# Causal attention scores: one mask product at the start of each bank, and two banks' score products in alternate row halves

## The chip, the cores and the metric

The kernel runs on all 8 cores of one Trainium2 chip, each core on its own two of the 16 batch rows, with no exchange between cores. The metric is device time in microseconds of the slowest core. Its TensorE (PE) multiplies, VectorE (DVE), ScalarE (ACT) and GpSimd (POOL) work beside it, and SyncE (SP) issues the transfers.

## The reference, cut to what matters

A two-layer decoder over x (16 x 256 x 128) with a context (16 x 1601 x 128). Layer 0: a Toeplitz convolution, cross attention over 1601 keys, and an FFN whose inputs and weights are rounded to FP4 in blocks of 16. Layer 1: a linear recurrence, the causal attention of this case, and a tanh layer. The causal attention has 16 heads of 8 channels, 256 queries and 256 keys (the first 256 rows of the context, since the key positions beyond the last query are masked for every query):

```python
qp = qp / jnp.sqrt(jnp.asarray(D, qp.dtype))
scores = jnp.einsum('bhqd,bhkd->bhqk', qp, kp)
causal = jnp.tril(jnp.ones((Sq, Sk), dtype=bool))
scores = jnp.where(causal[None, None, :, :], scores, -jnp.inf)
attn = jax.nn.softmax(scores, axis=-1)
out = jnp.einsum('bhqk,bhkd->bhqd', attn, vp)
```

## The kernel before, in words

Three stages follow each other: `stage_first`, `stage_cross` (the cross attention, with the FFN and recurrence of the core's batch row 0 woven in) and `stage_late`. The change touches `stage_late` alone, which runs from about 285 us to the end.

**The causal attention.** The 16 heads of a batch row n form 4 groups q of 4 heads. The heads are stacked in pairs: rows 0 to 63 of the stacks `Ks`, `Qu`, `Qs` hold one head of a pair and rows 64 to 127 the other, each as 8 slots of 8 channels (bf16 parts whose products sum to the precise score). So a score product has 64 contraction rows, in half o = 0 or 1. For each group:

- CMAX (n, q, j), j = 0 to 3: scores with the queries on the partitions, from which DVE takes the negated row maxima (L1678). Items j < 2 are the first 128 queries against the first 128 keys, for the halves o = 0 and 1; j = 2, 3 are the last 128 queries against all 256 keys.
- POOL splits the maxima into bf16 parts in the queries' spare slots (L1723 to L1729) after the fourth CMAX; CSHIFT transposes these queries (four products, L1383), and ACT copies them to `Qs` (L1567).
- CEXP (n, q, j): scores less the maximum, keys on the partitions; ACT takes Exp of them into `pT` (L1575). j < 2: first 128 keys, all 256 queries; j = 2, 3: last 128 keys, last 128 queries.
- CVALUE: 16 products of values and `pT` into one of two accumulators (L1486, L1488); CDEN: the sum of the exponentials, spread by a product (L1492), inverted by ACT, applied by POOL (n = 0) or DVE (n = 1); COUT: the output projection, 4 fp32 products (8 passes in the trace, L1496).

**The masked bank.** Each CMAX or CEXP item fills one PSUM bank. `masked` (L1387 on) writes it with four products: for each of its two heads i, a score product (L1393, 64 rows, 128 or 256 columns), and after it a mask product (L1396: the identity times a 128x128 mask of 0 and -1e30, 128 rows, 128 columns) which adds to the diagonal block. There are 64 such banks on a core: 2 batch rows x 4 groups x 8, and so 128 score products and 128 mask products. Half of the banks have 256-column score products, half 128-column ones.

**What sets the order.** `late_order` is a list of items written out by hand, and every engine goes through it in that order. Each item that writes a bank takes the next of a ring of 5 banks, and PE first waits until the reader of the item five before has let go (`late.freed`). Batch row 1's FFN and recurrence (XQUANT and HQUANT are ten steps on DVE each; GATE, UP, HQT, DOWN, MEAN, VARIANCE, RIN, ROUT) are woven between the causal groups of batch row 0; batch row 1's causal attention comes last, nearly alone. At seven items PE makes dummy products first, `keep_warm` (L1759), which read and write nothing that is used: 8 of 512 columns before CSHIFT (0, 0), 4 before GATE (1, 0), 3 before HQT (1, 0), 2 before RIN 1, 4 before QNATC 1, 4 before QSTACKA 1, 3 before VARIANCE (1, FINISH).

Of the kernel before, what the change touches and what calls it, by code (L numbers as in the profile page):

```python
# [19 lines left out]
P = 128  # L20
NCORES = 8
ROWS, L, E = 16, 256, 128
# [4 lines left out]
KCH = 512  # L27
# [593 lines left out]
BY_QUERY, BY_KEY = range(2)  # L621
# [9 lines left out]

QSTEPS = Quantizer.STEPS
NOT_ON_ACT = ("UP", "DOWN", "ROUT", "CMAX", "COUT", "XAPPLY", "XQUANT", "HQUANT", "KSTACK", "KREST", "QSTACKB")
WITHOUT_PE = ("XNORM", "XAPPLY", "XQUANT", "SIGMOID", "HQUANT", "KREST")


# [570 lines left out]
def late_order():  # L1207


    tops = lambda q: [("CMAX", (0, q, j)) for j in range(4)]  # L1210
    exps = lambda q: [("CSHIFT", (0, q))] + [("CEXP", (0, q, j)) for j in range(4)]
    tokens, hidden, gates, down = token_items(1), hidden_items(1), gate_items(1), down_items(1)
    causal = causal_items(1)
    out = tokens[0:1] + [("CVAL", 1)] + tops(0) + tokens[1:3]
    out += woven(tokens[3:], exps(0)) + tops(1)[0:2]
    out += gates[0:5] + tops(1)[2:] + tops(2)[0:1] + gates[5:] + tops(2)[1:] + [("CVALUE", (0, 0))]
    out += woven(hidden[0:8], exps(1) + exps(2)) + hidden[8:]
    centre, variance, r_in, r_out = recurrence_items(1)
    out += down[0:3] + tops(3)[0:2] + down[3:] + [centre] + tops(3)[2:] + [variance, ("CVALUE", (0, 1)), ("CDEN", (0, 0))]
    out += exps(3)[0:1] + [r_in] + exps(3)[1:3] + [r_out] + exps(3)[3:]  # L1220
    centre, variance, natural, *stacks = query_items(1)
    out += [centre, ("CVALUE", (0, 2)), variance, ("CDEN", (0, 1)), natural, ("CVALUE", (0, 3)), ("CDEN", (0, 2))]
    out += stacks + [("CDEN", (0, 3))]
    out += causal[0:8] + [("COUT", 0)] + causal[8:17] + norm_items(0, FINISH)[0:1] + causal[17:24] + norm_items(0, FINISH)[1:] + causal[24:]
    return out + norm_items(1, FINISH) + [(kind, n) for kind in ("FINAL", "TOKENS") for n in range(B)]


class Late:
# [141 lines left out]
    def pe(self, pe, kind, key, out):  # L1370
        mm, tr = self.nc.tensor.matmul, self.nc.tensor.transpose
# [12 lines left out]
                             src[:, k, h:h + 2, :].rearrange("p h r -> p (h r)"), identb)  # L1384
            return ins

        def masked(mask, diagonal, q, o, lhs, lhs_cols, rhs, rhs_cols):  # L1387


            w = rhs_cols.stop - rhs_cols.start  # L1390
            rows = slice(64 * o, 64 * o + 64)
            for i in range(2):
                mm(out[:, w * i:w * i + w], lhs[rows, 2 * q + i, lhs_cols], rhs[rows, 2 * q + i, rhs_cols],  # L1393
                   start=True, stop=False, skip_group_check=True)
                c = w * i + diagonal
                ins = mm(out[:, c:c + P], identb, self.masks[:, mask, :], start=False, stop=True, skip_group_check=True)  # L1396
            return ins

        if kind == "WEIGHT":
            pe.wait_ge(self.weights.quantised, 2 if key < 2 else 4)  # L1400
# [32 lines left out]
        elif kind == "VARIANCE":  # L1433
            pe.wait_ge(self.squared, at["MEAN", key])
            ins = mm(out[:, 0:L], cm[:, C_MEAN, :], self.sq[n][:, :], start=True, stop=True)  # L1435
        elif kind == "RIN":
            pe.wait_ge(self.normed, at["VARIANCE", (n, RECUR)])
            ins = mm(out[:, 0:L], wt[:, BW, :], self.y[n][:, :], start=True, stop=True)
        elif kind == "ROUT":
            pe.wait_ge(self.scanned, at["RIN", n])  # L1440
            ins = mm(out[:, 0:L], wt[:, CW, :], self.y[n][:, :], start=True, stop=True)
        elif kind in ("KNAT", "CVAL"):
            for k in range(TPC):
                ins = mm(out[:, tile(k)], g.ctxT[n][:, tile(k)], wt[:, K1 if kind == "KNAT" else V1, :], start=True, stop=True)
        elif kind == "KSTACK":
            pe.wait_ge(self.set_up, self.set_ups(0))
            pe.wait_ge(self.k_copies, 2 * at["KNAT", n])
            pe.wait_ge(self.k_split, at["KNAT", n])
            ins = turn(self.Kn[n], 4 * rest[0], 4)
        elif kind == "QNATC":  # L1450
            pe.wait_ge(self.normed, at["VARIANCE", (n, CAUSAL)])
            for k in range(TPC):
                ins = mm(out[:, tile(k)], self.y[n][:, tile(k)], wt[:, Q1, :], start=True, stop=True)
        elif kind in ("QSTACKA", "QSTACKB"):
            pe.wait_ge(self.q_split, 5 * at["QNATC", n])
            pe.wait_ge(self.set_up, self.set_ups(n))
            ins = turn(self.Qn[n], 4 * int(kind == "QSTACKB"), 4)
        elif kind == "CMAX":
            q, j = rest
            pe.wait_ge(*((self.q_in_a, at["QSTACKA", n]) if q < 2 else (self.q_in_b, at["QSTACKB", n])))  # L1460
            pe.wait_ge(self.k_in, at["KSTACK", (n, q // 2)])

            if j < 2:
                ins = masked(BY_QUERY, 0, q, j, self.Qu[n], slice(0, P), self.Ks[n], slice(0, P))
            else:
                ins = masked(BY_QUERY, P, q, j - 2, self.Qu[n], slice(P, L), self.Ks[n], slice(0, L))
        elif kind == "CSHIFT":
            pe.wait_ge(self.shift_split, 4 * self.group[n, rest[0]] + 4)
            ins = turn(self.Qn[n], 2 * rest[0], 2)
        elif kind == "CEXP":  # L1470
            q, j = rest
            pe.wait_ge(self.shifted, at["CSHIFT", (n, q)])

            if j < 2:
                ins = masked(BY_KEY, 0, q, j, self.Ks[n], slice(0, P), self.Qs[n], slice(0, L))
            else:
                ins = masked(BY_KEY, 0, q, j - 2, self.Ks[n], slice(P, L), self.Qs[n], slice(P, L))
        elif kind == "CVALUE":
            q, i = rest[0], at["CVALUE", key] - 1
            pe.wait_ge(self.exped, at["CEXP", (n, q, 3)])  # L1480
            pe.wait_ge(self.v_in, at["CVAL", n])
            self.values_out(pe, self.acc_out, i - 1)
            acc, p = self.acc[i % 2], self.pT[i % 2]
            for h in range(4):
                row = slice(32 * h, 32 * h + HD + 1)
                mm(acc[row, 0:L], self.v9[n][:, 0, 4 * q + h, :], p[:, h % 2, L * (h // 2):L * (h // 2) + L], start=True, stop=False,  # L1486
                   skip_group_check=True)
                ins = mm(acc[row, P:L], self.v9[n][:, 1, 4 * q + h, :], p[:, 2, tile(2 * (h % 2) + h // 2)],  # L1488
                         start=False, stop=True, skip_group_check=True)
        elif kind == "CDEN":  # L1490
            self.values_out(pe, self.acc_out, at["CVALUE", key])
            ins = mm(out[:, 0:L], cm[:, C_DEN, :], self.accS[n][:, rest[0], :], start=True, stop=True)  # L1492
        elif kind == "COUT":
            for q in range(QGROUPS):
                pe.wait_ge(self.out_norm[n], q + 1)
                ins = mm(out[:, 0:L], g.wp1[:, q, :], self.accS[n][:, q, :], start=(q == 0), stop=(q == QGROUPS - 1))  # L1496
        elif kind == "FINAL":
            pe.wait_ge(self.normed, at["VARIANCE", (n, FINISH)])
            ins = mm(out[:, 0:L], g.w123[:, :], self.y[n][:, :], start=True, stop=True)
        elif kind == "TOKENS":  # L1500
            pe.wait_ge(self.last_added, at["FINAL", n])
            for k in range(TPC):
                ins = tr(out[:, tile(k)], x[:, tile(k)], ident)
        ins.then_inc(self.made, 1)

    def act(self, act, kind, key, bank):
# [62 lines left out]
        elif kind == "CEXP":  # L1569
            q, j = rest  # L1570
            i = at["CVALUE", (n, q)] - 1
            if j == 0 and i >= 2:
                act.wait_ge(self.made, self.place[self.values[i - 2]])
            dst, w = (self.pT[i % 2][:, j, :], KCH) if j < 2 else (self.pT[i % 2][:, 2, L * (j - 2):L * (j - 1)], L)
# [163 lines left out]
def stage_late(nc, g, late, order):  # L1738

    with ExitStack() as ctx:  # L1740
# [12 lines left out]
        with nc.Block() as block:  # L1753
            @block.tensor
            def _(pe):
# [4 lines left out]
                                         start=True, stop=True)  # L1760

                for kind, key in order:
                    if kind in WITHOUT_PE:
                        continue
                    if (kind, key) == late.values[0]:
                        pe.wait_ge(acc_zeroed, 2)
                    keep_warm(WAITS.get((kind, key), 0))
                    if kind != "CVALUE":
                        i = where[kind, key] - len(ring)
                        if i >= 0:  # L1770

                            last = users[i]
                            pe.wait_ge(late.freed[last[0]], late.at[last])
                    late.pe(pe, kind, key, bank(kind, key) if kind != "CVALUE" else None)

            @block.scalar
            def _(act):
# [107 lines left out]
```

## Time and profile before

| | us |
|---|---|
| median of 3 runs (406.4 to 410.12) | 409.94 |
| profiled execution | 411.86 |
| its span on the slowest core, core 1 | 410.3 |
| spans of its 8 cores | 402.4 to 410.3 |
| PE busy in the span | 364.6 (89%) |
| DVE, ACT, POOL busy in the span | 239.2, 219.4, 79.4 |
| mean granted PE clock of its 8 cores, of full speed | 0.875 to 0.895 |

A row of the page's costliest groups reads: line, engine, operation, written tile <- read tiles, shapes, count | busy us, mean ns of one | idle of the engine just before them and who ended most of it. A row of a timeline reads: start and length in us, engine, line, operation, tiles, shapes, count, and in brackets the idle time before it and who ended it. Matmuls overlap in the pipe: the price of one in a stream is the distance from its start to the next start, not its length. A row of a table of windows gives the busy time (and instructions) of each engine in a stretch, and the granted PE clock: 1.00 is 2.4 GHz, 0.50 is 1.2 GHz.

### The profile page before, as it was taken

The page shows a single profiled execution, that of the slowest core. Times are in us where ns is not written, and L with a number is a line of the kernel's source. Part 1 is how long each engine was busy: PE and PEld are TensorE (multiplying, and loading weights), DVE is VectorE, ACT ScalarE, POOL GpSimd, SP SyncE. Part 2 cuts the span into 40 slices and gives each one's busy share as a digit, 9 for nine tenths or more (in the row PEclk, how much of TensorE's full clock was granted, in tenths as well). Part 3 has the DMA queues.
Part 4 walks back from the last instruction along what each step waited for, and adds up shares of the span by engine and source line. Part 5 has one row for each costly group of instructions (what it writes and reads, how often), then busy time and mean ns, then how long its engine had stood idle before and what let it go on. Part 6 is the DMA issues. An engine that isn't in the chain of part 4 may idle for free. (4 is left out here: it accounts for less than half of the span.)

```text
span 410.3 us, 9587 instructions; the slowest of 8 cores (402.4 to 410.3 us)
## 1 busy us (share of the span) xinstructions
PE 364.6 (89%) x3082; PEld 172.8 (42%) x3082; DVE 239.2 (58%) x581; ACT 219.4 (53%) x358; POOL 79.4 (19%) x150
## 2 busy tenths in 40 slices
PE   7579796699999899999988998998998998999794
PEld 2247664335433333334433333435354545543342
DVE  0656553667798788898699799324539122422021
ACT  1183243453277678787667786894243246033344
POOL 4074045164000020000306025001001011200000
PEclk9689898899999999999999999999568569665568
DMA  6994222101222100000000000000000000000000
GB/s 179 322 306 129 90 107 104 79 2 37 84 106 107 74 2 2 2 2 2 0 2 4 2 2 2 2 2 2 1 0 2 1 2 0 2 2 2 0 2 26
DMA packets 6672, 18.37 MB, mean 45 GB/s; under 512 B 912, under 2 KB 2912, under 8 KB 6624
## 3 DMA queue, kind: packets, MB, share of 16 engines
q1 hardware_dynamic: 6128, 17.59, 12.5%
q8 instruction: 28, 0.46, 0.5%
q10 hardware_dynamic: 496, 0.16, 0.2%
q14 instruction: 20, 0.16, 0.1%
HBM read 15.84 MB, written 1.90 MB: 43 GB/s over the span
## 5 line engine op out<-in xcount | busy, mean ns | idle before, releaser
L1101 DVE TENSOR_REDUCE mpart<-ring 128x1 f32<-128x401 f32 x256 | 134.6, 570 | 24.9 <-PE ring L894 23.1
L1059 ACT ACTIVATE pT<-sT 128x1024 f32<-128x1024 f32 (+1 forms) x104 | 104.7, 1023 | 19.4 <-PE sT L910 17.7
L894 PE MATMUL ring<-Kst,Qu 64*128 64x401 f16 x256 | 76.0, 336 | 4.7 <-DVE mpart L1101 3.2
L925 PE MATMUL acc<-pT,v 128*9 128x256 f32 (+1 forms) x832 | 64.2, 381 | 0.0
L894 PEld LDWEIGHTS ring<-Kst,Qu 64*128 64x128 bf16 x256 | 22.6, 93 | 61.0 <-issue 55.6
L910 PE MATMUL sT<-Qs,Kst 64*128 64x256 bf16 (+1 forms) x416 | 45.9, 272 | 0.1
L1396 PE MATMUL lring<-l_masks,identb 128*128 128x128 bf16 x128 | 34.0, 266 | 0.0
L1678 DVE TENSOR_REDUCE c_nmax<-lring 128x2 f32<-128x256 f32 (+1 forms) x32 | 17.5, 556 | 27.2 <-PE lring L1396 27.0
L1393 PE MATMUL lring<-Qs,Kst 64*128 64x256 bf16 (+1 forms) x64 | 20.2, 315 | 6.2 <-ACT Qs L1567 6.2
L1575 ACT ACTIVATE Kst<-lring 128x512 f32<-128x512 f32 (+1 forms) x32 | 15.7, 490 | 18.5 <-PE lring L1396 18.4
L910 PEld LDWEIGHTS sT<-Qs,Kst 64*128 64x128 f16 (+1 forms) x416 | 17.2, 95 | 12.6 <-issue 8.9
L925 PEld LDWEIGHTS acc<-pT,v 128*9 128x9 f32 (+1 forms) x832 | 12.5, 88 | 22.7 <-issue 22.4
L483 DVE SCALAR_TENSOR_TENSOR vs<-pv,tscale,bvb 128x256 f32<-128x256 f32 x32 | 13.9, 476 | 12.4 <-PE pv L307 12.4
L1396 PEld LDWEIGHTS lring<-l_masks,identb 128*128 128x128 bf16 x128 | 13.0, 101 | 18.0 <-issue 8.7
L1393 PE MATMUL lring<-Kst,Qu 64*128 64x128 bf16 (+1 forms) x64 | 18.8, 293 | 0.5 <-ACT Qu L1560 0.5
L424 ACT ACTIVATE vs<-vs 128x1024 f32<-128x1024 f32 x8 | 8.5, 1057 | 19.3 <-DVE vs L483 19.3
L1154 POOL TENSOR_TENSOR accS<-accS,rinv 128x256 f32<-128x256 f32 x8 | 5.8, 726 | 66.0 <-ACT rinv L1043 66.0
L307 PE MATMUL pv<-wvc,xcols 128*128 128x256 f32 x64 | 17.3, 408 | 0.5 <-DVE vs L483 0.5
L1567 ACT COPY Qs<-lring 128x512 bf16<-128x512 bf16 x8 | 4.6, 581 | 23.6 <-PE lring L1383 23.6
L881 PE MATMUL acc<-identb 128*128 128x256 bf16 x69 | 14.7, 279 | 0.0
L447 DVE BATCH_NORM_STATS2 st<-xnat 128x6 f32<-128x128 f32 x36 | 7.3, 279 | 12.2 <-DMA xnat<-in_x_rows_dram 12.2
L1638 DVE TENSOR_TENSOR l_y<-l_y,l_nrs 128x256 f32<-128x256 f32 x6 | 2.6, 426 | 20.0 <-ACT l_nrs L1551 20.0
(342 smaller groups left out, 514.4 us busy)
## 6 DMA issues: line engine op xcount, KB each, us to landing
Kst<-kscr SPq DMA_DIRECT2D x32, 200.1 KB
xnat<-in_x_rows_dram SPq DMA_DIRECT2D x4, 512.0 KB, 12.3
xcols<-in_x_cols_dram SPq DMA_DIRECT2D x4, 512.0 KB, 13.3
ctxT<-in_ctx_cols_dram SPq DMA_DIRECT2D x2, 800.5 KB, 11.0
kscr<-khl SPq DMA_DIRECT2D x4, 400.2 KB
wt<-in_weights_dram SPq DMA_DIRECT2D x1, 576.0 KB, 15.2
cm<-in_const_mats_dram SPq DMA_DIRECT2D x1, 512.0 KB, 13.5
wp<-in_wp_dram SPq DMA_DIRECT2D x2, 256.0 KB, 10.5
```

The costliest lines, as they stand in the source:

```text
L307: ins = nc.tensor.matmul(pv[:, m % 2, k, :], xcols[:, 2 * m + k, :], wvc[:, :], start=True, stop=True)
L483: ins = v.scalar_tensor_tensor(out=vs[:, m // 2 % VSB, t % 4, :], in0=pv[:, m % 2, k, :], scalar=scale[:, t:t + 1], in1=bvb[:, :], op0=ALU ...
L881: mm(acc[:, L:2 * L], g.identb[:, :], g.identb[:, :].unsqueeze(1).broadcast_to([P, 2, P]), start=True, stop=True, skip_group_check=True)
L894: mm(bank("UNIT", n)[:, 0:UCOL], Qu[b][64 * o:64 * o + 64, 2 * q + i, P * half:P * half + P], keys.Kst[b][64 * o:64 * o + 64, 2 * q + i, 4 ...
L910: ins = mm(sT[s % 2][0:r, o, L * i:L * i + L], keys.Kst[b][64 * o:64 * o + 64, 2 * q + i, P * kt:P * kt + r], Qs[b][64 * o:64 * o + 64, 2 ...
L925: ins = mm(acc[32 * i:32 * i + HD + 1, 0:L], keys.v9[b][0:r, kt, 4 * q + i, :], pT[s % PBUF][0:r, i % 2, L * (i // 2):L * (i // 2) + L], s ...
L1059: activation(pT[s % PBUF][0:r, :, :], sT[s % 2][0:r, :, :], ACT.Exp).then_inc(exp_done, 1)
L1101: v.tensor_reduce(mpart[gr % 2][:, half, 2 * i + o, c:c + 1], bank("UNIT", n)[:, 0:UCOL], AX.X, ALU.max)\
L1393: mm(out[:, w * i:w * i + w], lhs[rows, 2 * q + i, lhs_cols], rhs[rows, 2 * q + i, rhs_cols], start=True, stop=False, skip_group_check=True)
L1396: ins = mm(out[:, c:c + P], identb, self.masks[:, mask, :], start=False, stop=True, skip_group_check=True)
L1575: activation(dst, src[:, 0:w], ACT.Exp).then_inc(self.exped, 1)
L1678: v.tensor_reduce(dst, src[:, 0:w].rearrange("p (i k) -> p i k", i=2), AX.X, ALU.max, negate=True).then_inc(self.maxed, 1)
```

## The change

`start_with_mask` fills the start of each bank with one product: the identity times the mask, broadcast to both heads' diagonal blocks (256 columns, `start=True`). The score products then add to it (`start=False`); where the mask product didn't write, they overwrite. Two items j and j + 1 (the two row halves of the same rows and columns) are now made as one: PE waits for both banks of the ring, makes both mask products, waits for the stacks, and then makes the four score products in the order i = 0 o = 0, i = 0 o = 1, i = 1 o = 0, i = 1 o = 1, so that neighbours read different row halves and write different banks. The mask products stand ahead of the waits on the query and key stacks (CMAX) and on the shifted queries (CEXP). The two banks are signalled by the last score product of each half. CEXP's two pairs change places: the last 128 keys (128 columns a head) come first, the 256-column pair second, and the `pT` slices follow. `late_order` keeps pairs together: one CMAX item moves ahead of the SIGMOID items of batch row 1, and the weaving takes CEXP by pairs.

```diff
-        def masked(mask, diagonal, q, o, lhs, lhs_cols, rhs, rhs_cols):
...
-            for i in range(2):
-                mm(out[:, w * i:w * i + w], lhs[rows, 2 * q + i, lhs_cols], rhs[rows, 2 * q + i, rhs_cols],
-                   start=True, stop=False, skip_group_check=True)
-                c = w * i + diagonal
-                ins = mm(out[:, c:c + P], identb, self.masks[:, mask, :], start=False, stop=True, skip_group_check=True)
+        def start_with_mask(o, mask, w, diagonal):
+            part = out[o][:, 0:2 * w].rearrange("p (i c) -> p i c", i=2)[:, :, diagonal:diagonal + P]
+            mm(part, identb, self.masks[:, mask, :].unsqueeze(1).broadcast_to([P, 2, P]), start=True, stop=False,
+               skip_group_check=True)
+
+        def scores(q, lhs, lhs_cols, rhs, rhs_cols):
             w = rhs_cols.stop - rhs_cols.start
+            last = [None, None]
+            for i in range(2):
+                for o in range(2):
+                    rows = slice(64 * o, 64 * o + 64)
+                    last[o] = mm(out[o][:, w * i:w * i + w], lhs[rows, 2 * q + i, lhs_cols], rhs[rows, 2 * q + i, rhs_cols],
+                                 start=False, stop=True, skip_group_check=True)
+            return last
...
         elif kind == "CEXP":
             q, j = rest
+            for o in range(2):
+                start_with_mask(o, BY_KEY, P if j == 0 else L, 0)
             pe.wait_ge(self.shifted, at["CSHIFT", (n, q)])
-            if j < 2:
-                ins = masked(BY_KEY, 0, q, j, self.Ks[n], slice(0, P), self.Qs[n], slice(0, L))
+            if j == 0:
+                both_made(scores(q, self.Ks[n], slice(P, L), self.Qs[n], slice(P, L)))
             else:
-                ins = masked(BY_KEY, 0, q, j - 2, self.Ks[n], slice(P, L), self.Qs[n], slice(P, L))
+                both_made(scores(q, self.Ks[n], slice(0, P), self.Qs[n], slice(0, L)))
+            return
...
-    out += gates[0:5] + tops(1)[2:] + tops(2)[0:1] + gates[5:] + tops(2)[1:] + [("CVALUE", (0, 0))]
+    out += gates[0:5] + tops(1)[2:] + tops(2)[0:2] + gates[5:] + tops(2)[2:] + [("CVALUE", (0, 0))]
...
+                    keys = [key] if kind not in PAIRED else [key, key[0:2] + (key[2] + 1,)]
                     if kind != "CVALUE":
-                        i = where[kind, key] - len(ring)
-                        if i >= 0:
-                            last = users[i]
-                            pe.wait_ge(late.freed[last[0]], late.at[last])
+                        for k in keys:
+                            i = where[kind, k] - len(ring)
+                            if i >= 0:
+                                last = users[i]
+                                pe.wait_ge(late.freed[last[0]], late.at[last])
```

## Rows read from the trace of the kernel before

**Rows 1.** The page's first part: busy time of each engine.

```profile
PE 364.6 (89%) x3082; PEld 172.8 (42%) x3082; DVE 239.2 (58%) x581; ACT 219.4 (53%) x358; POOL 79.4 (19%) x150
```

**Rows 2.** Windows of core 1: PE, PEld, DVE, ACT, POOL, clock, DMA share, GB/s.

```profile
285.80:410.30 124.50, 110.03 (x548) 54.12 (x546) 41.34 (x108) 44.83 (x101) 10.36 (x36) 0.67 0.01 3
...
287.40:304.40 17.00, 16.18 (x55) 7.53 (x55) 6.80 (x27) 4.03 (x10) 1.02 (x4) 0.50 0.00 0
...
335.20:352.20 17.00, 15.53 (x113) 8.57 (x112) 5.99 (x14) 9.31 (x22) 2.90 (x4) 1.00 0.01 2
...
362.50:396.60 34.10, 31.22 (x165) 13.41 (x165) 4.66 (x10) 12.53 (x27) 1.79 (x8) 0.50 0.00 1
```

**Rows 3.** The page's costliest groups: the mask products and the masked banks' two readers.

```profile
L1396 PE MATMUL lring<-l_masks,identb 128*128 128x128 bf16 x128 | 34.0, 266 | 0.0
L1678 DVE TENSOR_REDUCE c_nmax<-lring 128x2 f32<-128x256 f32 (+1 forms) x32 | 17.5, 556 | 27.2 <-PE lring L1396 27.0
...
L1575 ACT ACTIVATE Kst<-lring 128x512 f32<-128x512 f32 (+1 forms) x32 | 15.7, 490 | 18.5 <-PE lring L1396 18.4
```

**Rows 4.** Timeline of PE in CEXP of the third group of batch row 1.

```profile
378.94 0.61 PE L1383 MATMUL lring<-identb,Qn 128*128 128x128 bf16 x4
380.37 0.37 PE L1393 MATMUL lring<-Qs,Kst 64*128 64x256 bf16 x1 [0.82 <-ACT Qs L1567]
380.67 0.29 PE L1396 MATMUL lring<-l_masks,identb 128*128 128x128 bf16 x1
380.89 0.39 PE L1393 MATMUL lring<-Qs,Kst 64*128 64x256 bf16 x1
...
382.53 0.29 PE L1393 MATMUL lring<-Qs,Kst 64*128 64x128 bf16 x1
382.75 0.29 PE L1396 MATMUL lring<-l_masks,identb 128*128 128x128 bf16 x1
382.97 0.29 PE L1393 MATMUL lring<-Qs,Kst 64*128 64x128 bf16 x1
```

**Rows 5.** Timeline of PE in CMAX of the first group of batch row 1.

```profile
349.50 0.23 PE L1393 MATMUL lring<-Kst,Qu 64*128 64x128 bf16 x1
349.66 0.23 PE L1396 MATMUL lring<-l_masks,identb 128*128 128x128 bf16 x1
349.82 0.28 PE L1393 MATMUL lring<-Kst,Qu 64*128 64x256 bf16 x1
350.03 0.23 PE L1396 MATMUL lring<-l_masks,identb 128*128 128x128 bf16 x1
```

**Rows 6.** Timeline of PE near the end of the cross attention: scores in alternate halves.

```profile
274.49 0.39 PE L910 MATMUL sT<-Qs,Kst 64*128 64x256 bf16 x4
274.81 0.62 PE L925 MATMUL acc<-pT,v 128*9 128x256 f32 x8
```

**Rows 7.** Timeline of PE: streams of dummy products with the identity, and what follows.

```profile
279.05 0.72 PE L983 MATMUL sT<-identb 128*128 128x256 bf16 x5
...
319.50 1.49 PE L1759 MATMUL lwarm<-identb 128*128 128x512 bf16 x3
320.78 1.49 PE L1424 MATMUL lring<-cm,l_h 128*128 128x128 f32 x6
```

**Rows 8.** Timeline of DVE from UP to the end of the hidden layer's rounding.

```profile
305.07 1.12 DVE L1627 TENSOR_TENSOR q_t<-lring,q_t 128x352 f32<-128x352 f32 x2 [4.86 <-ACT q_t L1534]
...
310.60 0.93 DVE L556 TENSOR_REDUCE q_top<-l_h 128x22 f32<-128x352 f32 x2
...
316.05 0.95 DVE L573 TENSOR_TENSOR l_h<-q_t,q_scale 128x352 f32<-128x352 f32 x2
```

**Rows 9.** Ahead of the first CSHIFT: a piece of the chain, and POOL's timeline.

```profile
289.27 3.41 PE lwarm L1759 x8
...
290.34 0.32 POOL L1723 TENSOR_TENSOR Qn<-c_nmax,c_zeros 128x8 bf16<-128x8 f32 x1 [4.94 <-DVE c_nmax L1678]
```

**Rows 10.** Timeline of DVE: the recurrence of batch row 1.

```profile
336.69 0.69 DVE L1642 TENSOR_TENSOR_SCAN l_y<-l_decay,l_hin 128x256 f32<-128x256 f32 x1 [3.29 <-ACT l_hin L1554]
```

More of the change, by code:

```diff
@@ L633 @@
 NOT_ON_ACT = ("UP", "DOWN", "ROUT", "CMAX", "COUT", "XAPPLY", "XQUANT", "HQUANT", "KSTACK", "KREST", "QSTACKB")
+PAIRED = ("CMAX", "CEXP")
 WITHOUT_PE = ("XNORM", "XAPPLY", "XQUANT", "SIGMOID", "HQUANT", "KREST")
@@ L1210, in late_order @@
     tops = lambda q: [("CMAX", (0, q, j)) for j in range(4)]
-    exps = lambda q: [("CSHIFT", (0, q))] + [("CEXP", (0, q, j)) for j in range(4)]
+    exps = lambda q: [[("CSHIFT", (0, q))]] + [[("CEXP", (0, q, j)), ("CEXP", (0, q, j + 1))] for j in (0, 2)]
+    one = lambda items: [[x] for x in items]
+    flat = lambda lists: [x for items in lists for x in items]
     tokens, hidden, gates, down = token_items(1), hidden_items(1), gate_items(1), down_items(1)
@@ L1214, in late_order @@
     out = tokens[0:1] + [("CVAL", 1)] + tops(0) + tokens[1:3]
-    out += woven(tokens[3:], exps(0)) + tops(1)[0:2]
-    out += gates[0:5] + tops(1)[2:] + tops(2)[0:1] + gates[5:] + tops(2)[1:] + [("CVALUE", (0, 0))]
-    out += woven(hidden[0:8], exps(1) + exps(2)) + hidden[8:]
+    out += flat(woven(one(tokens[3:]), exps(0))) + tops(1)[0:2]
+    out += gates[0:5] + tops(1)[2:] + tops(2)[0:2] + gates[5:] + tops(2)[2:] + [("CVALUE", (0, 0))]
+    out += flat(woven(one(hidden[0:8]), exps(1) + exps(2))) + hidden[8:]
     centre, variance, r_in, r_out = recurrence_items(1)
     out += down[0:3] + tops(3)[0:2] + down[3:] + [centre] + tops(3)[2:] + [variance, ("CVALUE", (0, 1)), ("CDEN", (0, 0))]
-    out += exps(3)[0:1] + [r_in] + exps(3)[1:3] + [r_out] + exps(3)[3:]
+    out += exps(3)[0] + [r_in] + exps(3)[1] + [r_out] + exps(3)[2]
     centre, variance, natural, *stacks = query_items(1)
@@ L1385, in turn, with both_made @@
             return ins
-        def masked(mask, diagonal, q, o, lhs, lhs_cols, rhs, rhs_cols):
+        def start_with_mask(o, mask, w, diagonal):
[3 more added lines that the diff above has]
+        def scores(q, lhs, lhs_cols, rhs, rhs_cols):
             w = rhs_cols.stop - rhs_cols.start
-            rows = slice(64 * o, 64 * o + 64)
+            last = [None, None]
             for i in range(2):
-                mm(out[:, w * i:w * i + w], lhs[rows, 2 * q + i, lhs_cols], rhs[rows, 2 * q + i, rhs_cols],
-                   start=True, stop=False, skip_group_check=True)
-                c = w * i + diagonal
-                ins = mm(out[:, c:c + P], identb, self.masks[:, mask, :], start=False, stop=True, skip_group_check=True)
-            return ins
+                for o in range(2):
[3 more added lines that the diff above has]
+            return last
+        def both_made(last):
+            for x in last:
+                x.then_inc(self.made, 1)
         if kind == "WEIGHT":
@@ L1459, in pe @@
             q, j = rest
+            pe.wait_ge(self.masks_in, 2)
+            for o in range(2):
+                start_with_mask(o, BY_QUERY, *((P, 0) if j == 0 else (L, P)))
             pe.wait_ge(*((self.q_in_a, at["QSTACKA", n]) if q < 2 else (self.q_in_b, at["QSTACKB", n])))
             pe.wait_ge(self.k_in, at["KSTACK", (n, q // 2)])
-            if j < 2:
-                ins = masked(BY_QUERY, 0, q, j, self.Qu[n], slice(0, P), self.Ks[n], slice(0, P))
-            else:
-                ins = masked(BY_QUERY, P, q, j - 2, self.Qu[n], slice(P, L), self.Ks[n], slice(0, L))
+            if j == 0:
+                both_made(scores(q, self.Qu[n], slice(0, P), self.Ks[n], slice(0, P)))
+            else:
+                both_made(scores(q, self.Qu[n], slice(P, L), self.Ks[n], slice(0, L)))
+            return
         elif kind == "CSHIFT":
@@ L1471, in pe @@
             q, j = rest
+            for o in range(2):
+                start_with_mask(o, BY_KEY, P if j == 0 else L, 0)
             pe.wait_ge(self.shifted, at["CSHIFT", (n, q)])
-            if j < 2:
-                ins = masked(BY_KEY, 0, q, j, self.Ks[n], slice(0, P), self.Qs[n], slice(0, L))
-            else:
-                ins = masked(BY_KEY, 0, q, j - 2, self.Ks[n], slice(P, L), self.Qs[n], slice(P, L))
+            if j == 0:
+                both_made(scores(q, self.Ks[n], slice(P, L), self.Qs[n], slice(P, L)))
+            else:
+                both_made(scores(q, self.Ks[n], slice(0, P), self.Qs[n], slice(0, L)))
+            return
         elif kind == "CVALUE":
@@ L1573, in act @@
                 act.wait_ge(self.made, self.place[self.values[i - 2]])
-            dst, w = (self.pT[i % 2][:, j, :], KCH) if j < 2 else (self.pT[i % 2][:, 2, L * (j - 2):L * (j - 1)], L)
+            dst, w = (self.pT[i % 2][:, j - 2, :], KCH) if j >= 2 else (self.pT[i % 2][:, 2, L * j:L * j + L], L)
             activation(dst, src[:, 0:w], ACT.Exp).then_inc(self.exped, 1)
@@ L1762, in _ @@
                 for kind, key in order:
-                    if kind in WITHOUT_PE:
+                    if kind in WITHOUT_PE or (kind in PAIRED and key[2] % 2 == 1):
                         continue
@@ L1767, in _ @@
                     keep_warm(WAITS.get((kind, key), 0))
+                    keys = [key] if kind not in PAIRED else [key, key[0:2] + (key[2] + 1,)]
                     if kind != "CVALUE":
-                        i = where[kind, key] - len(ring)
-                        if i >= 0:
-                            last = users[i]
-                            pe.wait_ge(late.freed[last[0]], late.at[last])
-                    late.pe(pe, kind, key, bank(kind, key) if kind != "CVALUE" else None)
+                        for k in keys:
[3 more added lines that the diff above has]
+                                pe.wait_ge(late.freed[last[0]], late.at[last])
+                    out = None if kind == "CVALUE" else [bank(kind, k) for k in keys]
+                    late.pe(pe, kind, key, out if kind in PAIRED or kind == "CVALUE" else out[0])
             @block.scalar
```

## The prediction, made before the changed kernel was run

> **What bounds the kernel now.** I read the page first: PE is busy 89% of the span, DVE 58%, ACT 53% [rows 1]. Then a table of windows, because only the last stage changes: from 285.8 us to the end PE is busy 110.0 of 124.5 us at a mean clock of 0.67, DVE 41.3, ACT 44.8 [rows 2]. So the stage is PE's, at half clock most of the time. The costliest groups show who waits: both readers of the masked banks, DVE's maxima and ACT's exponentials, sat idle 27.2 and 18.5 us ahead of them, for the mask product L1396 [rows 3]. Last the timelines, for prices. A product costs the distance to the next start.
>
> At half clock a 256-column score costs 0.30 to 0.33 (take 0.325), the mask after it 0.22, a 128-column score 0.22 and its mask 0.22 [rows 4]. At full clock they cost 0.21, 0.16, 0.16 and 0.16 [rows 5]. Columns alone at 1.2 GHz would be 0.213 and 0.107, at 2.4 GHz 0.107 and 0.053. So each of the four products of a bank carries about 0.107 beyond its columns, at either clock. A stream that keeps its shape doesn't carry it: five 256-column products with the identity have their starts 0.108 apart at full clock (their total of 0.72 less the last one's length, about 0.29), and three of 512 columns take 320.78 - 319.50 = 1.28 at half clock, 0.427 each, its columns alone [rows 7]. I call the 0.107 a switch.
>
> The Trainium skill ("TensorEngine Tiling (Array Packing)", Key Properties) says that a change of tiling mode drains TensorE; the trace agrees, in that only the alternation of 64-row and 128-row products shows the 0.107.
>
> **The change, part by part.** Two banks (a pair) cost now, at half clock, 4 x (0.325 + 0.22) = 2.18 us with 256 columns and 4 x 0.44 = 1.76 with 128; at full clock 4 x 0.37 = 1.48 and 4 x 0.32 = 1.28. After: two mask products of 256 columns, a switch, four scores, a switch.
>
> - Masks: 0.107 + 0.107 at full clock, 0.213 + 0.213 at half, weights hidden as in [rows 7], plus one switch of 0.107.
> - Four scores. The cross attention has this very stream, four 64-row products of 256 columns in alternate halves: first start 274.49, next shape at 274.81, 0.32 with its switch [rows 6]. That is 2 x 0.107 + 0.107: the halves overlap. At half clock 2 x 0.213 + 0.107 = 0.53. With 128 columns I take 0.27 at full clock (weight loads of about 0.1 may show) and 0.37 at half. Bounds: below, two products' columns and a switch (0.21 and 0.32); above, no overlap at all, four products' columns and a switch (256 columns: 0.53 and 0.96; 128: 0.32 and 0.53). I take the overlap because [rows 6] is the same shape.
> - New pairs: 256 columns 0.64 (full), 1.07 (half); 128 columns 0.59 and 0.90. Saved: 0.84, 1.11, 0.69, 0.86 (0.85 below).
> - Masks ahead of the waits: CEXP waits 0.82 for ACT's copy of the shifted queries [rows 4]. Both masks fit in: 0.43 more saved at half clock, 0.21 at full, for every group. The queue behind the wait is the same as before.
> - The wait for two ring banks: the pair needs the fourth and fifth item before it released, as single banks did. Costed at 0.2 once (four CMAX pairs in a row at 348.5). The first bank of a pair is signalled later than before, at most by three scores, by 0.3 to 0.5, and its reader is idle most of the stage. The second signal: nothing, one per bank as before. No transfer moves.
>
> Along the path, on the profiled core:
>
> 1. Tops of group 0, batch row 0. PE saves about 1.8, but ahead of CSHIFT stand eight dummies of 3.41 and POOL's split, which begins at 290.34 [rows 9] after DVE's four maxima. DVE ends them about 1.0 earlier, POOL at 290.8, CSHIFT moves from 292.5 to 290.9: **1.6**.
> 2. Exponentials of group 0 at half clock, 1.11 + 0.85 + 0.43, and one tops pair, 0.85: **3.2**.
> 3. From UP to the hidden layer's rounding DVE never rests: 305.07 to 317.0, 11.9 us, with the maxima among it [rows 8]. PE came to HQT at 320.78 [rows 7], 3.8 after it. Seven pairs on PE save 6.5 there, so DVE becomes the bound: **3.7** counts, 2.8 is lost.
> 4. Tops of group 3: 0.85 + 1.11 = **1.95**.
> 5. RIN to the first CMAX of batch row 1, 335.3 to 348.5: a chain of PE, ACT and DVE over small steps. The scan waits for ACT [rows 10], and the pair that was its cover (1.48) is now 0.6, so PE waits for ROUT and nothing is won. CEXP's large exponentials now come last, ahead of MEAN's squares on ACT, which may cost 0.1 to 0.4. Counted 0, with 0.25 for masks ahead of CMAX's wait: **0.25**.
> 6. Batch row 1, tops of groups 0 and 1: 0.69 + 0.84 + 0.69 + 1.11 = 3.3, less 0.2 for ring banks: **3.1**. Tops of group 2 at full clock: **1.5**. Tops of group 3: **1.95**. Exponentials of four groups: 4 x (1.11 + 0.85 + 0.43) = **9.6**. Here ACT is busy 12.5 of 34.1 and DVE 4.7 [rows 2], so nothing else is near.
>
> Sum: 1.6 + 3.2 + 3.7 + 1.95 + 0.25 + 3.1 + 1.5 + 1.95 + 9.6 = 26.9. The profiled execution took 411.86 (span 410.3), which gives 385.0; it stands 1.9 over the median of 409.94. Its slowest core was at half clock from 287.4 to 304.4 [rows 2]; a core that is at full clock for part of that has less to gain there (0.84 for 1.11), so for the median I count 26: **384**.
>
> **A rule against it.** Weights of the two masks are both for 128 rows. By the trace they load beside the running product [rows 7]. The Trainium skill ("TensorE: Matmul & The Clock Gate", Part 3, The mechanism) says that a weight load overlaps a running product only where their row groups differ; by that each second mask would show a load of about 0.1, 32 x 0.1 = 3.2 us, and the sum would be 24. The row contradicts it, so I leave the sum.
>
> **The rivals.**
>
> - *The readers bind* (0.13). Item 3 spreads: where PE is quick, DVE and ACT set the pace in batch row 0 too. For: item 3, and item 5's chain. Against: their idle 27.2 and 18.5 [rows 3]. Price: all of batch row 0's gain, 10.7: 395. The Trainium skill ("TensorEngine Tiling (Array Packing)", PSUM Bottleneck) says as much: after a speedup of TensorE the copies out of PSUM may be the bottleneck.
> - *The halves don't overlap* (0.08), the change not doing what it says. Price: 0.21 and 0.43 for 256 columns, 0.05 and 0.16 for 128, over some 25 pairs on the path, about 5 to 6: 390. Against: [rows 6].
> - *The clock rises* (0.20). The long half-clock stretch of 34.1 us [rows 2] is the one in which PE alternates; dummies in one shape, and the cross attention, were at full clock. With the switches gone from 7 of 8 places it may stay up. After the change the stretch has 34.1 - 11.5 = 22.6, some 20 of it PE work; by the pair's ratio, 0.64 to 1.07, that is 8 less: 376, and 371 if the earlier stretches rise too.
> - *The clock falls* (0.07). PE waits more in item 5, and the 17.0 us at full clock there [rows 2] with 15.5 of PE work may go to half: by the same ratio up to 10 more, 394.
> - *No change* (0.03): the readers bind and the clock falls together, with more lost to the two-bank wait.
> - *Slower* (0.03): the ring. If a pair could start only when the pair just ahead was read, PE would stand for two reads each time. By the mean read of 0.556 and 0.490 [rows 3] that is about 1.1 plus 0.3 of signals, 32 x 1.4 = 45 us, and 385 + 45 = 430. It turns to slower where the added wait passes 26.9 / 32 = 0.84 us a pair. Against: the ring asks for the fourth and fifth before, not the one just ahead.
>
> **How the numbers follow.** My forecast as summed has 0.46, its own range 379 to 389 (the bounds of the 128-column scores, item 5's cost, the half-clock share of item 2). The predicted time is 384. The range 374 to 396 takes in most of the raised clock and all of the readers' case, the halves in series and the fallen clock; outside lie the deepest of the raised clock, no change and slower, together somewhat under 0.2. About 1% either way, 4.1 us, is what a measurement can tell from no change. Faster by over 1%: 0.46 + 0.13 + 0.08 + 0.20 + 0.07 = 0.94; within: 0.03; slower: 0.03.
>
> **What would show it.** Right: 64 mask products of 256 columns in 32 twos, starts 0.107 or 0.213 apart; four scores with two starts nearly together twice, 0.3 to 0.5 to the next shape; the mask pair before the wait on `Qs`; PE idle 2 to 3 us before HQT, ended by DVE's rounding; PE waiting for the scan before ROUT. Wrong: scores' starts apart by their whole columns; waits of PE on maxima or exponentials before pairs; a clock that isn't half in most of batch row 1's exponentials.

## The result

The changed kernel takes 372.46 us (median of 4 runs, 368.44 to 376.98) against 410.03; the ratio of the comparable runs is 0.902, 95% interval 0.891 to 0.913. The forecast was 384, range 374 to 396: the sign and most of the gain were right, the time lies below the range. Some executions here have one die at a lower clock for a time; the ratio leaves them out, the median doesn't.

The profiled execution took 368.44 us (411.86 before). The last stage, from its first XTOK product to the end, is the mean of the 8 cores' 122.9 us before and 84.7 after, 38.2 less. PE's clock was at half for 73.3 us of the stage before and for 15.2 after (the stretches of half clock in the trace, cut to the stage). The rest of the difference lies ahead of the last stage, in code that is the same: the stage began at 284.2 on the mean before and 280.7 after. In the profiled executions of the kernels below it began either at 284.3 to 285.5 or at 280.7 to 281.6. The two groups part at one place, the small convolution products near 45 us: in the late group (the kernel before, and the runs with filled waits, 64-row masks, scores by half and masks twice) PE stands idle there for 2.8 to 3.1 us on the mean of the cores, with no wait that the profile shows, and in the early group (all the others) for at most 0.1. The longer cases look like this one, from the run with scores by half, core 2 (the changed kernel has no such idle time there):

```profile
46.91 0.52 PE L322 MATMUL pc<-toep,vs 128*32 128x16 f32 x32 [3.61 <-issue]
```

Why is open. These 3 to 5 us are no part of what the change does to the last stage, so I compare the stage by itself.

The page's slices of the span, PE and its clock:

```profile
PE   6468987769999999999999899999998767888774
...
PEclk9698999899999999999999999999999896799998
```

```profile
L1699 DVE TENSOR_REDUCE c_nmax<-lring 128x2 f32<-128x256 f32 (+1 forms) x32 | 15.8, 550 | 8.7 <-PE lring L1404 8.6
...
L1596 ACT ACTIVATE Kst<-lring 128x256 f32<-128x256 f32 (+1 forms) x32 | 13.8, 487 | 6.3 <-PE lring L1404 6.2
...
L1394 PE MATMUL lring<-l_masks,identb 128*128 128x256 bf16 x64 | 13.2, 290 | 1.6 <-DVE c_nmax L1699 1.1
```

Against [rows 3]: the mask products went from 128 of 34.0 us to 64 of 13.2 (busy times overlap, so these are not prices), and the readers' idle time from 27.2 and 18.5 us to 8.7 and 6.3. PE now waits for DVE's maxima ahead of some mask products; the kernel before has no such wait in its last stage.

The table of windows of core 5 (columns as in [rows 2]): the whole last stage, then its parts.

```profile
281.50:366.90 85.40, 63.93 (x488) 33.36 (x488) 40.15 (x109) 42.79 (x101) 10.98 (x37) 0.90 0.02 5
281.50:305.00 23.50, 17.29 (x131) 8.11 (x131) 19.14 (x63) 12.29 (x29) 3.60 (x13) 0.93 0.01 2
305.00:315.90 10.90, 9.36 (x44) 5.27 (x44) 3.19 (x7) 2.50 (x7) 0.27 (x2) 0.53 0.00 1
...
330.40:357.60 27.20, 21.43 (x202) 11.24 (x202) 12.39 (x27) 14.11 (x34) 4.31 (x17) 1.00 0.01 2
```

PE's busy time in the stage fell from 110.0 of 124.5 us [rows 2] to 63.9 of 85.4. Batch row 1's attention, 330.4 to 357.6, runs at 1.00 throughout; before, most of it was the 34.1 us at 0.50 of [rows 2]. The one long stretch at half clock left is around HQT and DOWN; it begins at 305.3, in PE's wait of 1.4 us for DVE's rounding.

Two pairs in batch row 1 at full clock, the timeline of PE on core 5:

```profile
337.44 0.29 PE L1404 MATMUL lring<-Qs,Kst 64*128 64x128 bf16 x4 [0.37 <-ACT Qs L1588]
337.88 0.38 PE L1394 MATMUL lring<-l_masks,identb 128*128 128x256 bf16 x2 [0.16 <-DVE c_nmax L1699]
338.19 0.39 PE L1404 MATMUL lring<-Qs,Kst 64*128 64x256 bf16 x4
338.51 0.70 PE L1446 MATMUL lring<-xT,cm 128*128 128x256 f32 x2
```

Two masks take 0.31 to the scores, four 256-column scores 0.32 to the next shape: 0.63 for a pair against 1.48 before, as summed (0.64). Four 128-column scores take 0.21 to 0.23, less than the 0.27 taken. At half clock, in batch row 0:

```profile
288.59 0.61 PE L1394 MATMUL lring<-l_masks,identb 128*128 128x256 bf16 x2
289.13 0.61 PE L1404 MATMUL lring<-Qs,Kst 64*128 64x256 bf16 x4
289.67 0.61 PE L1394 MATMUL lring<-l_masks,identb 128*128 128x256 bf16 x2
290.21 0.39 PE L1404 MATMUL lring<-Kst,Qu 64*128 64x128 bf16 x4
290.54 0.69 PE L1429 MATMUL lring<-cm,l_ytok 128*128 128x128 f32 x2
```

0.54 and 0.54 make 1.08 (1.07 summed), and 0.54 with 0.33 makes 0.87 (0.90 summed).

What PE waits for in the stage (who waited for whom: us in total, times, longest):

```profile
PE lring L1404 <- ACT Qs L1588: 5.2, 7, 1.2
PE lring L1386 <- POOL Qn L1750: 3.2, 4, 1.7
PE lring L1438 <- DVE l_h L573: 1.4, 1, 1.4
...
PE lring L1455 <- DVE l_y L1663: 1.2, 1, 1.2
PE lring L1394 <- DVE c_nmax L1699: 1.1, 3, 0.5
```

These are waits for the shifted queries (ACT), the split maxima (POOL), the hidden layer's rounding ahead of HQT, the scan ahead of ROUT, and ring banks (the last row). The first was 6.2 us before; the second is new.

### The profile page after: what moved, and what is told of

Same layout as the page of the kernel before. It is cut to its first block and busy times, and to the rows that moved or that the text cites. A ratio compares the mean times of both kernels' runs of the same rounds, so it can differ in the third digit from the quotient of the medians.

```text
span 366.9 us, 9427 instructions; the slowest of 8 cores (364.2 to 366.9 us)
## 1 busy us (share of the span) xinstructions
PE 312.7 (85%) x3018; PEld 148.7 (41%) x3018; DVE 239.9 (65%) x581; ACT 217.1 (59%) x358; POOL 79.8 (22%) x150
## 3 DMA queue, kind: packets, MB, share of 16 engines
q1 hardware_dynamic: 6128, 17.59, 14.5%
## 5 line engine op out<-in xcount | busy, mean ns | idle before, releaser
L911 PEld LDWEIGHTS sT<-Qs,Kst 64*128 64x128 f16 (+1 forms) x416 | 17.3, 95 | 12.6 <-issue 8.9
L926 PEld LDWEIGHTS acc<-pT,v 128*9 128x9 f32 (+1 forms) x832 | 12.5, 88 | 22.7 <-issue 22.4
L1699 DVE TENSOR_REDUCE c_nmax<-lring 128x2 f32<-128x256 f32 (+1 forms) x32 | 15.8, 550 | 8.7 <-PE lring L1404 8.6
L1596 ACT ACTIVATE Kst<-lring 128x256 f32<-128x256 f32 (+1 forms) x32 | 13.8, 487 | 6.3 <-PE lring L1404 6.2
L307 PE MATMUL pv<-wvc,xcols 128*128 128x256 f32 x64 | 16.4, 392 | 0.5 <-DVE vs L483 0.5
L447 DVE BATCH_NORM_STATS2 st<-xnat 128x6 f32<-128x128 f32 x36 | 7.1, 281 | 14.5 <-DMA xnat<-in_x_rows_dram 14.5
L167 POOL TENSOR_TENSOR kn<-kU,krs 128x512 f32<-128x512 f32 (+1 forms) x8 | 8.3, 1033 | 31.1 <-ACT krs L157 29.7
L1134 POOL TENSOR_TENSOR Qn<-emax,ezero 128x8 bf16<-128x8 f32 x8 | 1.8, 229 | 60.0 <-DVE emax L1107 60.0
L1394 PE MATMUL lring<-l_masks,identb 128*128 128x256 bf16 x64 | 13.2, 290 | 1.6 <-DVE c_nmax L1699 1.1
L307 PEld LDWEIGHTS pv<-wvc,xcols 128*128 128x128 f32 x64 | 11.2, 189 | 3.2 <-issue 1.8
## 6 DMA issues: line engine op xcount, KB each, us to landing
ctxT<-in_ctx_cols_dram SPq DMA_DIRECT2D x2, 800.5 KB, 11.1
```

The lines of the kernel that those rows point to most:

```text
L307: ins = nc.tensor.matmul(pv[:, m % 2, k, :], xcols[:, 2 * m + k, :], wvc[:, :], start=True, stop=True)
L911: ins = mm(sT[s % 2][0:r, o, L * i:L * i + L], keys.Kst[b][64 * o:64 * o + 64, 2 * q + i, P * kt:P * kt + r], Qs[b][64 * o:64 * o + 64, 2 ...
L926: ins = mm(acc[32 * i:32 * i + HD + 1, 0:L], keys.v9[b][0:r, kt, 4 * q + i, :], pT[s % PBUF][0:r, i % 2, L * (i // 2):L * (i // 2) + L], s ...
L1394: mm(part, identb, self.masks[:, mask, :].unsqueeze(1).broadcast_to([P, 2, P]), start=True, stop=False, skip_group_check=True)
L1699: v.tensor_reduce(dst, src[:, 0:w].rearrange("p (i k) -> p i k", i=2), AX.X, ALU.max, negate=True).then_inc(self.maxed, 1)
```

## The experiments

The last stage's length and its time at half clock are the means of the 8 cores in the profiled execution; the whole-kernel ratio is to the kernel before on the same chip.

| kernel | ratio (95%) | last stage us | of it at half clock |
|---|---|---|---|
| before | 1 | 122.9 | 73.3 |
| before, dummies in the waits | 0.982 (0.973 to 0.991) | 112.6 | 39.8 |
| before, one mask product first | 0.941 (0.935 to 0.947) | 101.5 | 41.5 |
| before, 64-row masks | 0.916 (0.910 to 0.922) | 88.9 | 27.3 |
| changed | 0.902 (0.891 to 0.913) | 84.7 | 15.2 |
| changed, again | 0.905 (0.897 to 0.912) | 84.4 | 14.1 |
| changed, scores by half | 0.900 (0.894 to 0.907) | 84.1 | 10.4 |
| changed, masks after the waits | 0.895 (0.889 to 0.901) | 85.7 | 13.1 |
| changed, no dummies | 0.898 (0.894 to 0.903) | 87.3 | 24.4 |
| changed, masks twice | 0.904 (0.897 to 0.912) | 84.2 | 2.7 |

The intervals of the last four ratios overlap; only the stage lengths tell them apart, and these come from one execution of 8 cores each. After the result, theory A was: two parts, a shorter sequence and a clock that stays up. The rivals put the gain on the clock alone (B, C), held that other engines bind by now (D), or gave the 0.107 another cause (F, against E).

**The changed kernel again.** The base of the others, unchanged.

> The changed kernel once more, as the base of the others. Both theories: 368 to 373 us, ratio 0.89 to 0.91 to the kernel before, last stage 84 to 86 us on every core with 12 to 17 us of it at half clock.

Measured: 371.36, ratio 0.905; every core's last stage 82.9 to 85.4 us. It repeats.

**Dummies in the kernel before's waits.**

```diff
                     keep_warm(WAITS.get((kind, key), 0))
+                    if kind == "CEXP" and key[2] == 0:
+                        keep_warm(2)
```

> The kernel before with two more dummy products of 512 columns between each CSHIFT and its exponentials, where PE sat idle 0.82 us waiting for ACT's copy. Nothing else changed, alternation of mask and score products included. Theory A (the clock is held down by the alternation of 64-row and 128-row products itself): half-clock time stays over 60 of the last 123 us, time 406 to 412. Rival C (the clock is held down by PE's waits): half-clock time falls under 40 us and the time to 390 to 400.

Measured: 406.38, ratio 0.982, comparable runs 401.5 to 406.4. Neither theory's numbers came whole. Of the stage, 39.8 us are at half clock, 33 less than before and just under C's bound of 40, with not one product of the attention changed; but the time is far from C's 390 to 400, and the median is at the edge of A's 406 to 412. The profiled execution also flatters the effect: the mean granted clock of its cores is 0.923, that of the three comparable ones 0.906 to 0.909, that of the kernel before on the same chip 0.887 to 0.894. I work out from these clocks and the spans (an estimate) 61 us at half clock in the whole of the profiled execution, 73 in the others and 89 before, so the others won little more than half as much. In the profiled execution the kernel alternated at full clock for long. Batch row 1 on core 3, PE's timeline:

```profile
356.99 0.59 PE L1759 MATMUL lwarm<-identb 128*128 128x512 bf16 x2
357.98 0.27 PE L1393 MATMUL lring<-Qs,Kst 64*128 64x256 bf16 x1 [0.39 <-ACT Qs L1567]
358.18 0.23 PE L1396 MATMUL lring<-l_masks,identb 128*128 128x128 bf16 x1
358.34 0.28 PE L1393 MATMUL lring<-Qs,Kst 64*128 64x256 bf16 x1
```

0.16 to 0.21 between starts is full clock, with alternation going on before and after. It fell to half at 363.6 and was back at full from 373.8. So alternation alone doesn't hold the clock down at once, nor do the filled waits keep it up for good. That alternation counts too is shown by the next two runs, which fill no wait. (Core 4 was the odd one here, with a last stage of 118.9 us. The mean of cores 0 to 3 alone is 112.1, half clock 38.9.)

It also prices the clock: core 3, with 31.8 us at half clock, has a last stage of 110.4, and core 1, with 51.1, has 115.2: 0.25 us for each us at half clock. Among the kernel before's own cores it is 0.26 (61.8 and 119.9 on core 6, 82.0 and 125.2 on core 1). Between the two kernels, which differ by the dummies alone, it is 10.3 us of stage for 33.4 of half clock, 0.31. It isn't a constant: in the changed kernel core 2 has 11.8 and 82.8, core 5 has 17.2 and 85.3, which is 0.46.

**One mask product first, banks singly.**

```diff
-            for i in range(2):
-                mm(out[:, w * i:w * i + w], lhs..., rhs..., start=True, ...)
-                c = w * i + diagonal
-                ins = mm(out[:, c:c + P], identb, self.masks[:, mask, :], start=False, stop=True, ...)
+            part = out[:, 0:2 * w].rearrange("p (i c) -> p i c", i=2)[:, :, diagonal:diagonal + P]
+            mm(part, identb, self.masks[:, mask, :].unsqueeze(1).broadcast_to([P, 2, P]), start=True, stop=False, ...)
+            for i in range(2):
+                ins = mm(out[:, w * i:w * i + w], lhs..., rhs..., start=False, stop=True, ...)
```

> The kernel before with only the first part of the change: in each bank one mask product of 256 columns, then the bank's two score products in their one row half; no pairs, nothing ahead of a wait. Places where a 64-row and a 128-row product meet: two a bank instead of four. Theory A at kept clock: 0.23 us less for a bank of either width at half clock and 0.2 at full, 14 us for 64 banks, some 11 on the path: 399; if the clock rises with it, 380 to 388. Rival B: clock and time as before, 405 to 410, since the halves don't alternate.

Measured: 386.76, ratio 0.941, inside theory A's second case and far from B's 405 to 410. The timeline of PE, core 2, at half clock:

```profile
357.69 0.40 PE L1393 MATMUL lring<-l_masks,identb 128*128 128x256 bf16 x1
358.01 0.61 PE L1396 MATMUL lring<-Qs,Kst 64*128 64x256 bf16 x2
358.55 0.40 PE L1393 MATMUL lring<-l_masks,identb 128*128 128x256 bf16 x1
358.88 0.39 PE L1396 MATMUL lring<-Qs,Kst 64*128 64x128 bf16 x2
```

A bank takes 0.32 + 0.54 = 0.86 for 1.09: its columns and two switches. With about the same half-clock time as the kernel with filled waits (41.5 and 39.8), its stage is 11.1 us shorter; so this first part of the change is worth about that at equal clock, where 128 switches of 0.107 are 13.7. What the pairs add (shared switches, overlapping halves, masks ahead of waits, the changed order of items, and 26 us less half clock) is the remaining 16.8 of the 38.2; the runs don't divide it further.

**Masks of 64 rows in the kernel before** (half of each mask is left out).

```diff
-                ins = mm(out[:, c:c + P], identb, self.masks[:, mask, :], start=False, ...)
+                ins = mm(out[:, c:c + P], g.identb[rows, :], self.masks[rows, mask, :], start=False, ...)
```

> The kernel before with each mask product cut to the 64 rows of its score product's half, so that no product of a bank changes the row shape (half of each mask is left out). Theory E (the 0.107 us beyond the columns is the change of shape): starts at 0.11 after a 256-column score and 0.05 to 0.11 after the others at full clock; last stage 90 to 100 us, kernel 375 to 387. Rival F (it is a weight load that cannot run beside a product in the same rows): starts as before, 0.21 and 0.16, and time as before, 405 to 412.

Measured: 379.51, ratio 0.916, last stage 88.9. The timeline of PE, core 0:

```profile
346.10 0.27 PE L1393 MATMUL lring<-Kst,Qu 64*128 64x256 bf16 x1
346.21 0.21 PE L1396 MATMUL lring<-l_masks,identb 64*128 64x128 bf16 x1
346.27 0.27 PE L1393 MATMUL lring<-Kst,Qu 64*128 64x256 bf16 x1
346.37 0.21 PE L1396 MATMUL lring<-l_masks,identb 64*128 64x128 bf16 x1
346.44 0.27 PE L1393 MATMUL lring<-Kst,Qu 64*128 64x256 bf16 x1
```

0.11 and 0.06 where [rows 5] have 0.21 and 0.16. The same order and count of products, each with its own weights and all in one row half, lose nearly the whole 0.107. Theory E holds and F falls: the price is the change of row shape, not the weight load. The Trainium skill ("TensorE: Matmul & The Clock Gate", Part 3, The mechanism) has weight loads overlap a running product only in another row group; these rows contradict that sentence, as [rows 7] did. The half-clock time fell too, from 73.3 to 27.3 us, with no wait filled.

**Scores by half.**

```diff
-            for i in range(2):
-                for o in range(2):
+            for o in range(2):
+                for i in range(2):
```

> The changed kernel with the four score products in the order o=0 i=0, o=0 i=1, o=1 i=0, o=1 i=1, so only the middle two neighbours are in different halves. Theory A (the gain has two parts, a shorter sequence at a given clock, about 26 us, and a clock that stays up, about 12 us; the halves overlap): two products in one half take their columns one after the other, 0.1 to 0.2 us more for a pair of 256 columns and 0.05 to 0.1 for one of 128 at full clock, 2 to 4 us in all, clock as in the changed kernel: 371 to 375. Rival B (it is mostly the clock, and the clock hangs on the overlap of the halves): the half-clock time of the last stage goes back over 40 us and the kernel to 385 or more.

Measured: ratio 0.900, stage 84.1: no loss at all. The timeline of PE, core 0:

```profile
340.57 0.38 PE L1394 MATMUL lring<-l_masks,identb 128*128 128x256 bf16 x2
340.88 0.40 PE L1404 MATMUL lring<-Qs,Kst 64*128 64x256 bf16 x4
341.21 0.70 PE L1446 MATMUL lring<-xT,cm 128*128 128x256 f32 x2
```

Four scores take 0.33, as in alternate order (0.32). In the order written, even with the middle two side by side, three columns' lengths and a switch would be 0.43. The trace shows how: the two scores that signal their banks are issued second and fourth, but start third and fourth (341.002 and 341.008, the others at 340.882 and 340.888), so the first score of the second half started ahead of the second of the first. So the halves overlap in either of the two orders; the alternation in the title of the change buys nothing here. Both theories priced this wrongly.

**Masks after the waits.**

```diff
-            for o in range(2):
-                start_with_mask(o, BY_KEY, P if j == 0 else L, 0)
             pe.wait_ge(self.shifted, at["CSHIFT", (n, q)])
+            for o in range(2):
+                start_with_mask(o, BY_KEY, P if j == 0 else L, 0)
```

(and the same for CMAX)

> The changed kernel with the two mask products of a pair behind the waits on the stacks instead of ahead of them. Theory A (clock and sequence both): each of the eight waits on the shifted queries loses its cover, 0.21 us at full clock (0.43 at half), 2 to 3 us in all, and PE stands idle longer in each: if the clock hangs on these idle times, as the run with dummies in the waits says, the half-clock time of the last stage rises from 15 us too, and the kernel is 4 to 10 us slower than the changed one. Rival D (other engines bind by now): under 1 us.

Measured: 371.35, ratio 0.895, stage 85.7, 1.0 to 1.3 us over the changed kernel, half clock 13.1. The waits row of core 1 shows where it goes:

```profile
PE lring L1394 <- ACT Qs L1588: 7.0, 7, 1.5
```

7.0 against 5.2 us in the changed kernel. It falls between the two expectations: filling the wait is worth about 1 us of the stage, and the clock doesn't hang on it. The whole-kernel ratio doesn't show this 1 us.

**Masks twice.**

```diff
+            for _ in range(2):
-            mm(part, identb, ...)
+                mm(part, identb, ...)
```

> The changed kernel with each mask product made twice, the same product again (the mask is added by the second only, since it begins the bank anew): 64 more products of 256 columns, 6.9 us of PE at full clock. It measures how much of the last stage is still PE's. If PE binds as it did before the change: 5 to 7 us slower than the changed kernel, 376. Rival D (other engines and waits bind by now): 1 to 3 us slower, since the waits take them up. Clock as in the changed kernel or higher.

Measured: 375.91, ratio 0.904, stage 84.2. The median is what was expected if PE still bound, but not for that reason. The profiled execution is 2.4 us longer than that of the run with masks after the waits on the same chip; its stage begins 3.8 later (285.4 against 281.6) and is 1.5 shorter. The window of its last stage on core 2:

```profile
288.90:373.00 84.10, 65.38 (x552) 36.92 (x552) 40.48 (x109) 42.84 (x101) 11.14 (x37) 0.99 0.02 5
```

64 more products (552 against 488) and the stage is not longer, at 0.99 of full clock. This is less than even rival D's number. About 3 of the added 6.9 us go into PE's waits, which add up to 16.5 us in the stage against 19.5 in the changed kernel (the wait for ACT's copy alone went from 5.2 to 3.8). Some 12 us less half clock pay for 3 us or more, by the slopes above. So the result says that products put ahead of the waits cost little, not that PE's products cost nothing: at an unchanged clock about 3 us of the 6.9 would have stayed, by this estimate.

**No dummies.**

```diff
-                    keep_warm(WAITS.get((kind, key), 0))
+                    pass
```

> The changed kernel without the 28 dummy products of the last stage. If the clock hangs on PE's idle times: half-clock time of the last stage goes from 15 to 25 us or more and the kernel is 2 to 6 us slower. If the denser sequence alone holds it up: half-clock time as before, and 0 to 2 us faster, since the dummies stand mostly in waits.

Measured: 372.17, ratio 0.898, stage 87.3, 2.6 to 2.9 longer, with 24.4 us at half clock, close to what was expected if the clock hangs on PE's idle times. The new sequence alone doesn't keep the clock as high; the 28 dummies still earn about 3 us of the stage. Most of the fall from 73.3 us stays without them. The mean granted clocks of all four executions agree: 0.946 to 0.956, where the changed kernel run again has 0.960 to 0.966. On core 1, the FFN's gates, after a wait that dummies had filled:

```profile
293.56 5.03 PE L1433 MATMUL lring<-l_wgu,l_xqT 128*128 128x352 f32 x8 [0.71 <-ACT l_xqT L1551]
298.38 0.64 PE L1394 MATMUL lring<-l_masks,identb 128*128 128x256 bf16 x2
```

4.8 us to the next start, against 2.4 in the changed kernel (292.19 to 294.55).

## Why the prediction was wrong, step by step

By the forecast's numbered steps, from start to start on the two profiled cores (core 1 before, core 5 after):

| step | before | after | saved | forecast |
|---|---|---|---|---|
| 1, start to first CSHIFT | 7.4 | 5.5 | 1.9 | 1.6 |
| 2, to UP on DVE | 12.6 | 7.2 | 5.4 | 3.2 |
| 3, to HQT | 15.7 | 11.6 | 4.1 | 3.7 |
| 4, to RIN | 14.5 | 11.8 | 2.7 | 1.95 |
| 5, to CMAX of batch row 1 | 13.3 | 12.9 | 0.4 | 0.25 |
| 6, to MEAN of the last norm | 52.5 | 27.2 | 25.4 | 16.15 |
| the tail after it | 9.2 | 9.3 | 0 | 0 |

**Right.** The price of a pair to 0.01 to 0.06 us at both clocks. The cover of the waits is near its full-clock price: 8 x 0.21 = 1.7 us by the forecast, 1.0 to 1.3 when the masks stand behind the waits. Step 3: DVE binds, and PE waits 1.4 us for the rounding ahead of HQT, after dummies of 0.8 (2 to 3 idle were forecast, dummies not set apart). Step 5: PE waits 1.2 for the scan and nothing is won; the cost feared for ACT's squares didn't show. The ring: mask products wait 1.1 on DVE and 0.4 on ACT in all, far from the slower case. The eight maxima of step 6 are one block of DVE now (330.86, 3.92 us), the two-bank wait cost 0.44 there, 0.2 forecast.

**The step that failed** is the clock. The forecast summed steps 2 and 4 and most of step 6 at the half clock of [rows 2] and [rows 4], and gave the raised clock 0.20. It rose: batch row 1's exponentials ran at 1.00, which is the last of the forecast's own signs of being wrong, and half clock in the stage went from 73.3 to 15.2 us. Step 6 is 9.2 us over its sum, and step 2 is 2.2 over, much of it in products that the change doesn't touch: COUT's 8 fp32 passes took 3.7 us and take 1.8, the gates 3.9 and 2.4. The rival's price, 376 or 371 with the earlier stretches, was near what came; the comparable runs of the first result are 368.4 and 369.1. My low end of 374 cut off the very end of that rival at which everything rises, and its chance was too small: the change takes away what the stretch at half clock had in particular, and I had seen dummies and the cross attention run at full clock.

A sum at full clock, from the same prices: steps 2, 4 and 6 become 2.4, 1.5 and 12.9, 22.4 in all with steps 1, 3 and 5 as they were; 58 us less half clock at 0.25 to 0.26 adds 15. That is 37 for the 38.2 of the stage; with the 0.31 that the added dummies show, it is 40. It is worked out afterwards. The nearest thing to a change of the clock alone is the run with filled waits, and its traced execution won more clock than its others, so the split is a consistent account and not a proof. **Shown** by runs: the 0.107 is the change of row shape (64-row masks); the clock rises with fewer switches and unchanged waits (one mask product first, 64-row masks), and with filled waits and unchanged products (dummies before), and dummies help to hold it in the changed kernel (no dummies); products put ahead of the waits no longer lengthen the stage (masks twice). **Not tried**: the price of the overlap of the halves by itself, of the broadcast against two masks of 128 columns, of the exchanged CEXP pairs and the moved CMAX item, which came with the change, and of an earlier CSHIFT, which the waits on ACT's copy (5.2 us) point to.

## What to carry to other kernels

Look at the row shape of neighbours in a stream of small products: here each meeting of a 64-row and a 128-row product cost 0.107 us at either clock, twice a 128-column product's own columns at full clock, so group products by shape and put a shared mask or bias first for several banks at once. When a stage is at half clock, price a change at both clocks, and give the raised clock a large chance if the change takes away what set the half-clock stretches apart; the clock's part here (an estimated 15 us or more of 38) was more than half the size of the direct one. Once PE's work is shortened, double a part of it as an experiment before shortening it more: here doubled masks ahead of the waits cost the stage nothing, in part because the clock rose, so the waits on ACT, POOL and DVE are the next place to look.

## What the runs showed of the hardware that was not expected

Score products of both row halves overlapped as well when written half by half: 0.33 for four of 256 columns, 0.32 in alternate order; the starts don't follow the order of issue there. 64-row products with different weights in one row half followed each other at 0.11 and 0.06 us, their columns alone. And the same code ahead of the last stage fell into two groups, ending at 280.7 to 281.6 or 284.2 to 285.5 us (means of 8 cores), by whether PE stood idle about 3 us in the middle of one run of small products, for no wait that the profile shows; that is more than several of the differences studied here.
